# Cross-attention on one core: U's products cut into even rounds of sixteen array tiles, and the probability transposes at another place in VectorE's order

**Trace summary.** The page is one execution under the profiler, slowest core; times in us unless marked ns, Lnnn a source line. Parts: engine busy times, 40 slices in busy tenths (PEclk is TensorE's granted clock), DMA queues, the critical chain, the costliest instruction groups (busy, mean ns, idle before and its releaser), DMA issues.

```text
span 689.1 us, 22249 instructions
## 1 busy us (share of the span) xinstructions
PE 657.8 (95%) x9020; PEld 454.1 (66%) x9020; DVE 436.5 (63%) x656; ACT 408.8 (59%) x782; POOL 311.9 (45%) x275
## 2 busy tenths in 40 slices
PE   8989999999899998999999998999989999999877
PEld 8655666676576666666566666667657666666556
DVE  3376676666567666567657667567666766757761
ACT  5665666656556565656656665566656655665441
POOL 1326436363543635445453633636454363544441
PEclk9999999999999999999999999999999999999999
DMA  5301202011020110102011020201102011010000
GB/s 148 86 5 29 59 16 60 26 36 40 11 67 17 49 35 26 45 16 67 18 37 48 3 65 18 57 27 36 40 11 67 17 47 37 9 33 17 17 25 25
DMA packets 55531, 25.69 MB, mean 37 GB/s; under 512 B 28752, under 2 KB 55120, under 8 KB 55440
## 3 DMA queue, kind: packets, MB, share of 16 engines
q1 hardware_dynamic: 54864, 23.74, 13.1%
q10 hardware_dynamic: 576, 0.53, 0.3%
HBM read 19.66 MB, written 4.19 MB: 35 GB/s over the span
## 4 chain that ended last, share of the span: by engine, by line
PE 90%; issue 4%; DVE 3%; ACT 1%; DMA 1%; DVEq 0%; SPq 0%
PE ps_s L773 17%; PE ps_r L833 12%; PE ps_r L826 11%; PE ps_r L667 10%; PE ps_r L668 8%; PE ps_r L669 8%; PE ps_o L667 6%; PE ps_o L668 6%; PE ps_o L669 6%; PE ps_r L674 1%; PE ps_r L885 1%; DVE ct_lo L559 1%; PE ps_r L680 1%; DMA c_in<-in_ctx 1%; DVE p_t L610 1%
## 5 line engine op out<-in xcount | busy, mean ns | idle before, releaser
L406 POOL TENSOR_TENSOR p_sb<-p_sb,rowinv 128x1024 f32<-128x1024 f32 x64 | 121.7, 1902 | 231.6 <-DVE rowinv L632 231.6
L446 ACT ACTIVATE g_sb<-ps_r 128x512 f32<-128x512 f32 x240 | 142.7, 596 | 77.0 <-PE ps_r L669 72.4
L454 ACT ACTIVATE u_sb<-ps_r 128x384 fp32r<-128x384 f32 x256 | 104.9, 495 | 126.7 <-PE ps_r L833 126.7
L417 POOL TENSOR_TENSOR u_sb<-u_all,u_sb 128x384 fp32r<-128x384 f32 x128 | 126.8, 1010 | 89.2 <-ACT u_all L462 89.2
L618 DVE TENSOR_TENSOR u_sb<-ps_r,u_sb 128x384 fp32r<-128x384 f32 x128 | 65.4, 553 | 145.5 <-ACT u_sb L454 145.5
L833 PE MATMUL ps_r<-p_t,c_u 32*32 32x128 f32 x3072 | 154.0, 274 | 0.0
L826 PE MATMUL ps_r<-p_t,c_u 32*32 32x384 f32 x3072 | 133.0, 495 | 12.6 <-DVE p_t L610 10.1
L773 PE MATMUL ps_s<-g_sb,h_t 128*64 128x512 f32 x512 | 124.0, 605 | 0.4 <-ACT h_t L439 0.4
L833 PEld LDWEIGHTS ps_r<-p_t,c_u 32*32 32x32 f32 x3072 | 97.1, 103 | 39.9 <-issue 39.1
L667 PE MATMUL ps_o<-u_sb,b_hi 128*128 128x256 f32 (+1 forms) x396 | 115.1, 291 | 7.7 <-issue 7.7
L668 PE MATMUL ps_o<-u_sb,b_hi 128*128 128x256 f32 (+1 forms) x396 | 111.3, 281 | 0.0
(11 more groups left out here) (77 smaller groups left out, 692.3 us busy)
## 6 DMA issues: line engine op xcount, KB each, us to landing
c_u<-in_ctx SPq DMA_DIRECT2D x128, 48.0 KB, 1.9
x_in<-in_x SPq DMA_DIRECT2D x16, 256.0 KB, 2.8
x_res<-in_x SPq DMA_DIRECT2D x32, 128.0 KB, 2.2
out_x<-x_res SPq DMA_DIRECT2D x32, 128.0 KB, 1.9
c_in<-in_ctx SPq DMA_DIRECT2D x16, 192.0 KB, 3.1
g_sb<-in_L_xattn_Wq ACTq DMA_DIRECT2D x1, 512.0 KB, 5.3
g_sb<-in_L_xattn_Wo SPq DMA_DIRECT2D x1, 512.0 KB, 10.2
g_sb<-in_L_xattn_Wk SPq DMA_DIRECT2D x1, 384.0 KB, 4.9
```

The costliest lines, as they stand in the source:

```text
L406: nc.gpsimd.tensor_tensor(probs[:, :, :], probs[:, :, :], rowinv[:, :].unsqueeze(2).to_broadcast([P128, HEADS, NK]), ALU.mult).then_inc(p_ ...
L417: nc.gpsimd.tensor_tensor(u_chunk(u_lo, p, c), u_all[n][:, :].rearrange("p (h q) -> p h q", q=BLK), u_chunk(u_hi, p, c).bitcast(F32), ALU. ...
L446: nc.scalar.activation(g_sb[(p // GP + 1) % 2][:, HSTEP * (p % GP) + i, :], g_bank(i, step_like(it, p)), ACT.Copy).then_inc(g_out, 1)
L454: nc.scalar.activation(u_chunk(u_hi, p, c), u_bank(c), ACT.Copy).then_inc(u_hi_done, 1)
```

**Timings so far.**

| | before |
|---|---|
| median of 3 runs | 693.46 us (692.53 to 695.96) |
| profiled execution: its time / span | 690.95 us / 689.1 us |
| PE busy | 657.8 us, 95% of the span, 9020 instructions |
| PE weight loads busy | 454.1 us, 66%, 9020 |
| VectorE (DVE) busy | 436.5 us, 63% |
| ScalarE (ACT) busy | 408.8 us, 59% |
| GpSimd (POOL) busy | 311.9 us, 45% |
| chain that ended last | PE 90%, issue 4%, DVE 3%, ACT 1%, DMA 1% |
| of it: scores L773 / riders L833 / mains L826 | 17% / 12% / 11% |
| granted TensorE clock | 0.997 of full speed |
| TensorE waited for `p_t` ahead of U, 100 to 600 us | 4.0 us, 12 times |

**Computes.**

```python
h = layernorm(x, gamma, beta)                       # x: (128, 64, 128)
Q, K, V = h @ Wq, context @ Wk, context @ Wv        # context: (128, 64, 96), 16 heads of 64
attn = softmax(einsum('bihd,bjhd->bhij', Q, K), axis=-1) * scale
out = einsum('bhij,bjhd->bihd', attn, V).reshape(B, NQ, 1024) @ Wo + bo
return x + out
```

**Change tried.** U's mains (384 columns on three column groups) and riders (128 columns on the fourth) become one loop: three thirds `j`, two key halves `b`, four row groups `c`, four column groups `i`, each product 128 columns wide. There are 96 products instead of 48 in a step, in six rounds of sixteen. In VectorE's order the block transposes for the next U stand behind this step's two low parts of U, ahead of the row maxima, instead of at the start of the next step; the residual addition stands behind the subtraction instead of before it.

```diff
-        def rider_third(c, j):
-
-            return ps_r[DC:P128, U_BANK[c], 0:QUARTER].rearrange("p (r j q) -> p r j q", j=3, q=BLK)[:, :, j, :]
+        def u_third(c, i, j):
+
+            bank = ps_r[THIRD * i:THIRD * i + THIRD, U_BANK[c], 0:QUARTER]
+            return bank.rearrange("p (r j q) -> p r j q", j=3, q=BLK)[:, :, j, :]
...
             def probs_blocks(it, p):
 
-                if has_u(step_like(it, p)):
-                    wait(dve, p_done, it, p, lambda P: P - 1)
+                if has_u(step_like(it, p) + 1):
+                    wait(dve, p_done, it, p, lambda P: P)
                     for c in range(CHUNKS):
-                        wait(dve, u_done[c], it, p, lambda P: 4 * u_count(P, 1))
+                        wait(dve, u_done[c], it, p, lambda P: 4 * u_count(P + 1, 1))
                     nc.vector.transpose(p_t[:, :, :, :].rearrange("p b h q -> p h b q"),
-                                        p_sb[p % 2][:, :, :].rearrange("p h (b k) -> p h b k", k=BLK)
+                                        p_sb[(p - 1) % 2][:, :, :].rearrange("p h (b k) -> p h b k", k=BLK)
                                         ).then_inc(pt_done, 1)
...
             def step(it, p):
                 like = step_like(it, p)
-                probs_blocks(it, p)
...
                 for c in range(DVE_CHUNKS):
                     u_low(it, p, c)
+                probs_blocks(it, p)
...
                     nc.vector.tensor_reduce(rowmax[:, :], scores, AX_X, ALU.max).then_inc(max_done, 1)
-                if has_rows(like):
-                    residual(it, p)
...
                                             ALU.subtract).then_inc(sub_done, 1)
+                if has_rows(like):
+                    residual(it, p)
...
-                def main(c, b):
-                    rows = slice(BLK * c, BLK * c + BLK)
-                    for j in range(3):
-                        third = slice(THIRD * j, THIRD * j + THIRD)
-                        last = nc.tensor.matmul(ps_r[third, U_BANK[c], 0:QUARTER], c_u[g][rows, t, b, third],
-                                                quads_of(rows, b)[:, :, 0:3, :], start=(b == 0), stop=(b == 1))
-                        if b == 1:
-                            last.then_inc(u_done[c], 1)
-
-                def rider(c, j, b):
-                    rows = slice(BLK * c, BLK * c + BLK)
-                    last = nc.tensor.matmul(rider_third(c, j), c_u[g][rows, t, b, THIRD * j:THIRD * j + THIRD],
-                                            quads_of(rows, b)[:, :, 3, :], start=(b == 0), stop=(b == 1))
-                    if (j, b) == (2, 1):
-                        last.then_inc(u_done[c], 1)
-
-                for b in range(2):
-                    for c in range(CHUNKS):
-                        main(c, b)
-                    for n in range(3 * b, 3 * b + 3):
+                for j in range(3):
+                    for b in range(2):
                         for c in range(CHUNKS):
-                            rider(c, n // 2, n % 2)
+                            rows = slice(BLK * c, BLK * c + BLK)
+                            for i in range(4):
+                                third = THIRD * (i if i < 3 else j)
+                                last = nc.tensor.matmul(u_third(c, i, j), c_u[g][rows, t, b, third:third + THIRD],
+                                                        quads_of(rows, b)[:, :, j if i < 3 else 3, :],
+                                                        start=(b == 0), stop=(b == 1))
+                                if (j, b) == (2, 1):
+                                    last.then_inc(u_done[c], 1)
```

**Forecast.** The prediction took TensorE, busy 95%, to bound the kernel. Its terms, -25 + 9 - 4, summed to -20 us, of which it took a part: 678 us, range 662 to 702.

**Effect.** Change in run time: +11.6%.

The kernel after takes 777.1 us (median of 4 runs, 766.3 to 779.4) against 693.0 us (4 runs, 690.5 to 696.0): a ratio of 1.116, 95% interval 1.103 to 1.129. It is 84 us slower, where 15 us faster was forecast. The profiled execution took 779.4 us, with a span of 777.6 us; it counts as a slow run and the ratio leaves it out, though two of the other three took 776.7 and 777.6 us.

The account below looks back on a forecast made before the run.

Parts of the forecast that it names:

- instruction issue: U on TensorE: 384 instructions instead of 192, at 8 ns each 3.1 us a U, giving 735 us; chance of slower 0.24.
- the term of 25 us: U on TensorE: twelve instructions a tile at 0.16 us, about 2.1 us, removes 0.4 us a step, 25 us in 64 steps.
- +9 and -4 us: VectorE's moved transposition: ct_lo 0.6 us later, 15 times, 9 us back; TensorE's start wait for p_t goes, 4 us.

**Why the prediction was wrong.**

**The main cause.** The prediction gave a 25 us gain to U and named instruction issue only as a steady rate. What failed is the step that took TensorE's instructions to be there whenever it wants them. The change doubles the instructions of U, from 192 to 384 a step with weight loads, and they are used up faster than TensorE is given new ones. They come in transfers of 16 KB (126 of them, 2.06 MB; before 83 and 1.36 MB). In the loop, in four steps of every eight, U stops behind one fixed matmul, until 1.2 to 1.6 us after a transfer has ended. The first 63 steps have 29 such stops, 1.5 to 2.0 us long on average; in 13 of them TensorE's clock then falls from 2.4 to 1.2 GHz for 3.4 us or more. Steps with such a stop hold 74 of the 85 us by which the first 63 steps are longer. As an estimate by terms, the gaps are 50 us, the clock some 26, and the longer U of every step 11, less 2 for the order on VectorE, which adds up to the 85. Put back alone, the old products gave 691.5 us, without a stop; the new products alone, with VectorE's old order, gave 785.4 us. With half of the columns left out of every product, but as many instructions, the kernel still took 785.4 us, with the stops behind the same matmuls and longer. With the old products and 48 more of a single column each, it took 799.2 us and stopped behind the same matmuls, 25 times for 28 us in all; 66 us more are the 1.03 us by which every U grew.

The Trainium skill, "Runtime: NRT & Kernel Launch", section "Instruction fetch mechanics", says that instructions are refilled in blocks of 16 KiB, 256 instructions each, that the next block is fetched while the current one executes, and that crossing a block is mostly hidden. The trace agrees on the size: 2.06 MB in 126 transfers, and twice 256 instructions from one stop to the next. That it is hidden holds for U in the kernel before, and not in the kernel after. From a transfer's start to the matmul that waited for it pass 2.3 to 2.9 us (by the medians, 0.51 to 3.05 us and 1.64 to 4.24 us into U), and from the start of the 256 instructions ahead of that matmul to the matmul itself 2.7 to 3.9 us. In a whole U 384 instructions issue in 2.47 us, so 256 of them last 1.65 us; in the kernel before they last 7.1 us at the least.

**U's time without a stop: the term of 25 us.** The prediction took 0.16 us for each 128-column instruction of a tile from the last sixteen of the old U, which it read as the time in which four tiles work alone, and got 2.1 us for U, 0.4 less than before. A whole U of the kernel after takes 2.67 us to the scores, 0.17 more than before: with sixteen tiles a tile takes a matmul every 0.21 us (2.47 us for twelve). The old U does end with riders alone, but for less time than was read. Its last mains start together with those sixteen and run for 0.48 of the 0.64 us over which the sixteen start (TensorE's timeline of the kernel before):

```profile
309.08 0.48 PE L826 MATMUL ps_r<-p_t,c_u 32*32 32x384 f32 x1
```

The reading is off in a second way: sixteen starts on four tiles have fifteen intervals, so 0.64 us makes 0.17 us a tile, not 0.16. The work that fills the idle tiles cost more than the idling. With 64 columns it is 0.16 us (1.89 us for twelve), so columns count too; the runs don't split the 0.21 us further. This step turns -25 us into +11 us.

**Instruction issue, named as the way to be slower.** The prediction put it as a steady 8 ns each, 3.1 us a U and 735 us. No row gave the 8 ns. The direction was right and the form wrong: whole U's issue at 6.4 ns (2.47 us for 384), and the loss comes in lumps, which no steady rate shows. The prediction never asked from where, and how fast, the instructions arrive, though the page before lists the queue, 83 transfers in 689 us, and TensorE waited for "issue" once in each turn of the loop, 5 times with 7.7 us from 100 to 600 us, until 1.5 to 1.6 us behind a transfer's end. And its 735 us left out what a stop does to the clock: among stopped steps, those with a halved clock are 2.45 us longer than those without, with gaps only 0.5 us longer, so, as an estimate, about 2 us each and 26 us in 13 steps.

**VectorE's order: +9 and -4 us.** This part was right in kind and small either way. The transpose between the low parts and the row maxima delays ct_lo, which costs 0.27 us, not 0.6, in one step of four (4 us), and the wait for p_t that goes is worth 0.40 us in one step of four (6 us). Alone it made the kernel 0.3 to 0.8% faster, 691.5 against 696.2 us, of which these two sizes explain 2 us; the prediction had it slower by 5 us.

**What stays open.** Whether 384 instructions a step could run without loss in another order. Two orders that spread them, with other work between U's halves, took out all but 1 and 5 of the 31 gaps inside U and still took 821.4 and 823.4 us, since the split lengthened a loop over VectorE and ScalarE to 11.47 and 11.58 us a step. With that loop opened by ScalarE's order the kernel took 783.9 us with 3 gaps left inside U's halves: the four stopped steps of eight lost half of their excess, and the others gained as much by waits that the order made. In the last two of these orders one stop in each turn of the loop moved into the work between the halves, 1.0 to 1.8 us long. So that spreading takes most of the stops away is shown; that it gives the time back is not.

**What to carry to other kernels.**

Count instructions per microsecond, not only columns: cutting a product in three to balance array tiles multiplied weight loads and matmuls, and a stretch that used 256 instructions in 1.65 us, where the next ones came after 2.7 to 3.9 us, stopped in its middle. In a profile such stops read as "issue" ahead of a matmul inside an unbroken run of one line, in a loop always behind the same instruction, with the instruction queue's transfers beside them. Before work is moved into the middle of a long stage to thin it out, follow the chain from that stage's end back to its own start: if it is as long as the step, all that is put inside is added to every step.

**What the runs showed of the hardware that was not expected.**

- An instruction transfer of 16 KB takes 0.9 to 1.4 us in the kernel before and up to 1.7 us in the kernel after (medians 0.99 and 1.06 us), and where TensorE had stopped it goes on 1.2 to 1.6 us after a transfer's end, in 91 stops of four kernels.
- A stop of 1.5 to 2 us in a stage that is otherwise full can be followed by 3.4 us at the lower clock, but isn't always (13 of 29 steps). With half the columns, where the gaps are longer, 2.1 us on average, and U does less, it followed in 27 of 31, and the trace has 126.7 us at that level.
- Products of one column are not free: 48 of them (192 instructions) made a whole U 1.03 us longer, 5.4 ns an instruction. Whole U's of 384 instructions issue at 6.4 ns with 128 columns and at 4.9 ns with 64.
